# Mixture-of-experts bias folded into row 127 of the first weights, which are stored less their last row

## The edit

Since the channels of a row sum to zero, the product with `w1` is the same with each row of `w1` less row 127, and row 127 is then zero and free. It takes the bias, and channel 127 of the transposed rows is set to 1 once and no longer written. The fourth matmul of the first product goes (78 in all). For this each expert's load now has six DMAs where it had two: 112 and 15 rows of the first weights, row 127 of them broadcast to 112 and 15 partitions of a new tile `e_row` (254 KB), the bias row, and the second weights as before. GpSimd has one more 128x512 subtraction per expert. The bias tiles hold 128 columns where they held 640, with six small bias loads instead of twelve.

```diff
@@ -145,9 +145,11 @@
         w1 = sb("w1", [P, EXP, 2, HID], F32R)
         w2 = sb("w2", [P, EXP, CH, 2, P], F32R)
 
-        eb_raw = [sb(f"eb_raw{l}", [96, HID + P]) for l in range(2)]
-        eb_part = sb("eb_part", [96, HID + P], BF16)
-        eb = [sb(f"eb{l}", [96, HID + P], BF16) for l in range(2)]
+        e_row = sb("e_row", [P, 2, HID])
+
+        eb_raw = [sb(f"eb_raw{l}", [96, P]) for l in range(2)]
+        eb_part = sb("eb_part", [96, P], BF16)
+        eb = [sb(f"eb{l}", [96, P], BF16) for l in range(2)]
 
         stats = sb("stats", [P, 4, 6])
         mv = sb("mv", [P, 4, 2])
...
@@ -292,8 +295,7 @@
 
             for l in range(2):
                 for r in (0, 32, 64):
-                    sp.dma_start(eb_raw[l][r:r + EXP, 0:HID], ins[f"L{l}_ffn_b1"]).then_inc(eb_ld[l], 16)
-                    sp.dma_start(eb_raw[l][r:r + EXP, HID:HID + P], ins[f"L{l}_ffn_b2"]).then_inc(eb_ld[l], 16)
+                    sp.dma_start(eb_raw[l][r:r + EXP, :], ins[f"L{l}_ffn_b2"]).then_inc(eb_ld[l], 16)
 
             def load_expert(l, e):
 
...
@@ -302,7 +304,11 @@
                     sp.wait_ge(e_split, n - 1)
                 if l == 1 and e < 2:
                     sp.wait_ge(S[0]["comb"], 4 * (2 * e + 2))
-                sp.dma_start(e_raw[:, n % 2, 0:HID], ins[f"L{l}_ffn_W1"][e]).then_inc(e_ld[n % 2], 16)
+                first_w, last_row = ins[f"L{l}_ffn_W1"][e], ins[f"L{l}_ffn_W1"][e, P - 1:P, :]
+                for rows in (slice(0, P - 16), slice(P - 16, P - 1)):
+                    sp.dma_start(e_raw[rows, n % 2, 0:HID], first_w[rows, :]).then_inc(e_ld[n % 2], 16)
+                    sp.dma_start(e_row[rows, n % 2, :], last_row.to_broadcast([rows.stop - rows.start, HID])).then_inc(e_ld[n % 2], 16)
+                sp.dma_start(e_raw[P - 1:P, n % 2, 0:HID], ins[f"L{l}_ffn_b1"][e:e + 1, :]).then_inc(e_ld[n % 2], 16)
                 sp.dma_start(e_raw[:, n % 2, HID:2 * HID].rearrange("p (k d) -> p k d", k=CH),
                              ins[f"L{l}_ffn_W2"][e].rearrange("(k p) d -> p k d", p=P)).then_inc(e_ld[n % 2], 16)
 
...
@@ -374,11 +380,14 @@
                 n = l * EXP + e
                 if l == 1 and e == 0:
                     pool.wait_ge(S[0]["g2"], NT)
-                pool.wait_ge(e_ld[n % 2], 32 * (n // 2 + 1))
+                pool.wait_ge(e_ld[n % 2], 96 * (n // 2 + 1))
                 raw = e_raw[:, n % 2, :]
                 jobs = ((w1[:, e, 0, :], w1[:, e, 1, :], raw[:, 0:HID]),
                         (w2[:, e, :, 0, :], w2[:, e, :, 1, :], raw[:, HID:2 * HID].rearrange("p (k d) -> p k d", k=CH)))
-                for hi, _, src in jobs:
+                nc.gpsimd.tensor_tensor(raw[:, 0:HID], raw[:, 0:HID], e_row[:, n % 2, :], ALU.subtract).then_inc(e_diff, 1)
+                for hi, _, src in reversed(jobs):
+                    if src is jobs[0][2]:
+                        pool.wait_ge(e_diff, n + 1)
                     nc.gpsimd.tensor_copy(hi, src).then_inc(e_hi, 1)
                 pool.wait_ge(e_hi, 2 * (n + 1))
                 for hi, lo, src in jobs:
...
@@ -649,8 +658,7 @@
                         pe.wait_ge(s["act"], i - 1)
                     dst = bank[2 + p][:, :]
                     three(dst, (xTh[:, p, :], xTl[:, p, :]),
-                          [w1[:, bass.ds(e, 1), part, :] for part in range(2)], stop=False)
-                    nc.tensor.matmul(dst, pick[:, bass.ds(e, 1), :], eb[l][:, 0:HID], start=False, stop=True).then_inc(s["g1"], 1)
+                          [w1[:, bass.ds(e, 1), part, :] for part in range(2)]).then_inc(s["g1"], 1)
 
                 def turn_h(i, p, again=True):
                     pe.wait_ge(s["act"], i + 1)
...
@@ -672,7 +680,7 @@
                                          skip_group_check=True)
                         nc.tensor.matmul(dst, hTl[:, p, at], w2[:, bass.ds(e, 1), c, 0, :], start=False, stop=False,
                                          skip_group_check=True)
-                    nc.tensor.matmul(dst, pick[:, bass.ds(e, 1), :], eb[l][:, HID:HID + P], start=False, stop=True, skip_group_check=True).then_inc(s["g2"], 1)
+                    nc.tensor.matmul(dst, pick[:, bass.ds(e, 1), :], eb[l][:, :], start=False, stop=True, skip_group_check=True).then_inc(s["g2"], 1)
 
                 pe.wait_ge(e_split, EXP * (l + 1))
                 pe.wait_ge(once["ebias"], 4 * l + 4)
...
@@ -765,7 +773,7 @@
                     act.wait_ge(s["xt"], i + 1)
                     if again:
                         act.wait_ge(s["g1"], i - 1)
-                    nc.scalar.copy(xTh[:, p, :], bank[p][:, 0:P]).then_inc(s["xth"], 1)
+                    nc.scalar.copy(xTh[0:P - 1, p, :], bank[p][0:P - 1, 0:P]).then_inc(s["xth"], 1)
 
                 def activate(i, p, again=True):
                     act.wait_ge(s["g1"], i + 1)
...
@@ -801,7 +809,10 @@
         @block.vector
         def _(dve):
             nc.vector.memset(blank[:, 0:P], 0.0)
-            nc.vector.memset(blank[:, P:ROW], float(NOWHERE)).then_inc(blank_set, 1)
+            nc.vector.memset(blank[:, P:ROW], float(NOWHERE))
+            nc.vector.memset(e_row[:], 0.0).then_inc(blank_set, 1)
+            nc.vector.memset(xTh[:].bitcast(F32), 1.0)
+            nc.vector.memset(xTl[:].bitcast(F32), 0.0)
             nc.vector.memset(mv[:], 1.0)
             nc.vector.memset(ones_b[:], 1.0)
             nc.vector.memset(v[:].rearrange("p a c h d -> p (a c h d)"), 0.0)
...
@@ -850,7 +861,7 @@
                 first, second, third = [slice(32 * k, 32 * k + EXP) for k in range(3)]
                 raw, dst = eb_raw[l], eb[l]
                 if stage == 0:
-                    dve.wait_ge(eb_ld[l], 16 * 6)
+                    dve.wait_ge(eb_ld[l], 16 * 3)
                     nc.vector.tensor_copy(dst[first, :], raw[first, :])
                 if stage > 0 or l > 0:
                     dve.wait_ge(once["ebias"], 4 * l + stage)
...
@@ -1178,7 +1189,7 @@
                 def rows_lo(i, p):
                     dve.wait_ge(s["xth"], i + 1)
                     nc.vector.tensor_copy(dest[:, bass.ds(i, 1)], xin[:, p, P:ROW])
-                    parts_lo(xTl[:, p, :], xTh[:, p, :], bank[p][:, 0:P]).then_inc(s["xtl"], 1)
+                    parts_lo(xTl[0:P - 1, p, :], xTh[0:P - 1, p, :], bank[p][0:P - 1, 0:P]).then_inc(s["xtl"], 1)
 
                 def hidden_lo(i, p):
                     dve.wait_ge(s["hth"], i + 1)
```

More of the change, by code:

```diff
@@ L239, in program @@
         wTc = sem("weights_copied")
+        e_diff = sem("expert_first_weights_less_last_row")
         e_hi = sem("expert_weights_hi")
```

## The program it belongs to

```python
def _ln_t(v, eps=1e-05):
    m = jnp.mean(v, axis=-1, keepdims=True)
    s = jnp.var(v, axis=-1, keepdims=True)
    return (v - m) / jnp.sqrt(s + eps)
...
for e in range(E):                       # E = 8 experts, top 2 of them per token, hidden 512
    h = act(x_flat @ W1[e] + b1[e])      # gelu in layer 0, relu in layer 1
    y = h @ W2[e] + b2[e]
    out = out + combine[:, e:e + 1] * y
...
x = x + _L0_conv_ref(_ln_c(x), ...)      # attention, layer 0
t = t + _L0_ffn_ref(_ln_t(t), ...)       # experts, layer 0
x = x + _L1_conv_ref(_ln_c(x), ...)      # attention, layer 1
t = t + _L1_ffn_ref(_ln_t(t), ...)       # experts, layer 1
```

## Baseline

| | us |
|---|---|
| median of three runs | 697.2 |
| the profiled execution | 694.62, span 692.8 |
| attention of layer 0 and routing, then first tile of the expert loop | to 228.7 |
| expert loop of layer 0 (PE busy 99.40 of the 102 us from 228 to 330, granted clock 0.97) | 228.7 to about 334 |
| attention of layer 1 and routing | about 339 to 570 |
| expert loop of layer 1 (PE busy 99.58 of the 102 us from 570 to 672, granted clock 0.98) | 570.5 to about 675 |
| PE, DVE, ACT, POOL busy in all | 537.4, 408.3, 292.2, 197.5 |

### Its profile

One profiled execution on the slowest core, in us unless ns is written; L12 is line 12 of the kernel. 1 busy time (PEld: TensorE's weight loads), 2 busy tenths in 40 slices (PEclk: granted clock), 3 DMA queues, 4 the chain that ended last, 5 costly groups with the idle time before them and its releaser, 6 DMA issues.

```text
span 692.8 us, 14618 instructions
## 1 busy us (share of the span) xinstructions
PE 537.4 (78%) x4066; PEld 433.8 (63%) x4067; DVE 408.3 (59%) x1610; ACT 292.2 (42%) x936; POOL 197.5 (29%) x210
## 2 busy tenths in 40 slices
PE   1788887979861899999278888978988519999980
PEld 1567766757641687888156676767766407887870
DVE  6556766466675355555466758767455744555545
ACT  1256544434500455555046555635444105555540
POOL 0700012062245133333124100314134442343330
PEclk9999996759855799999799999967677559999995
DMA  7206999921121111111403100011000011111116
GB/s 224 61 1 85 134 141 138 144 69 32 32 51 42 39 43 50 50 45 43 143 10 111 45 1 2 17 31 47 5 11 17 31 42 43 44 52 50 45 33 182
DMA packets 72053, 41.38 MB, mean 60 GB/s; under 512 B 21928, under 2 KB 67677, under 8 KB 71877
## 3 DMA queue, kind: packets, MB, share of 16 engines
q1 hardware_dynamic: 67460, 32.24, 23.6%
q0 software_dynamic: 4544, 8.54, 3.5%
HBM read 21.61 MB, written 19.96 MB: 60 GB/s over the span
## 4 chain that ended last, share of the span: by engine, by line
PE 55%; DVE 17%; DMA 9%; SPq 8%; issue 6%; POOL 3%; ACT 2%; DVEq 0%; POOLq 0%; ACTq 0%
PE bank L671 7%; PE bank L433 6%; PE bank L495 6%; SPq L305 6%; PE bank L660 5%; PE bank L435 4%; PE bank L457 4%; PE bank L434 4%; PE bank L477 4%; DMA e_raw<-L_ffn_W 3%; PE bank L653 3%; DVE xn L972 2%; PE bank L673 2%; PE bank L451 2%; DVE x_tokens L885 2%
## 5 line engine op out<-in xcount | busy, mean ns | idle before, releaser
L729 ACT ACTIVATE probs<-bank,negmax 128x128 f32<-128x128 f32 (+1 forms) x256 | 96.7, 383 | 146.3 <-DVE negmax L1079 146.1
L412 POOL DMA_INDIRECT expert_results<-ysb,dest_i x78 | 76.6, 982 | 149.5 <-DVE ysb L1194 148.3
L1079 DVE TENSOR_REDUCE negmax<-bank 128x2 f32<-128x256 f32 (+1 forms) x128 | 59.3, 463 | 90.3 <-PE bank L457 90.2
L401 POOL DMA_INDIRECT routed_rows<-xn,slots x64 | 61.8, 966 | 176.4 <-DVE slots L1022 161.0
L1030 DVE TENSOR_TENSOR hTl<-bank,hTh 128x512 fp32r<-128x512 f32 x78 | 54.0, 692 | 92.0 <-ACT hTh L781 92.0
L671 PE MATMUL bank<-w,hTh 128*128 x312 | 82.1, 341 | 0.6 <-DVE hTl L1030 0.3
L477 PE MATMUL bank<-cst,probs 128*88 128x128 f32 (+1 forms) x384 | 73.7, 308 | 2.6 <-ACT pT L738 1.4
L774 ACT ACTIVATE work<-bank 128x512 f32<-128x512 f32 x78 | 46.6, 597 | 62.3 <-PE bank L653 62.3
L495 PE MATMUL bank<-pT,v 88*32 88x128 f32 (+1 forms) x768 | 62.3, 304 | 9.7 <-ACT pT L738 9.1
L673 PE MATMUL bank<-w,hTl 128*128 x312 | 69.0, 221 | 0.0
L382 POOL CAST w<-e_raw 128x512 fp32r<-128x512 f32 x32 | 18.8, 617 | 151.6 <-DMA e_raw<-L_ffn_W 151.6
(11 more groups left out here) (174 smaller groups left out, 1274.6 us busy)
## 6 DMA issues: line engine op xcount, KB each, us to landing
routed_rows<-blank SPq DMA_DIRECT2D x3, 2773.5 KB, 23.8
e_raw<-L_ffn_W SPq DMA_DIRECT2D x32, 256.0 KB, 3.2
xin<-routed_rows SPq DMA_DIRECT2D x78, 64.5 KB, 1.8
e_raw<-expert_results SPq DMA_DIRECT2D x8, 256.0 KB, 3.6
work<-expert_results SPq DMA_DIRECT2D x8, 256.0 KB, 5.5
expert_results<-ysb,dest_i POOLq DMA_INDIRECT x78, 2.4
cst<-consts SPq DMA_DIRECT2D x1, 1094.5 KB, 5.3
x_tokens<-x SPq DMA_DIRECT2D x4, 256.0 KB, 5.4
```

The costliest lines, as they stand in the source:

```text
L401: nc.gpsimd.indirect_dma_start(xs_dram, bass.IndirectOffsetOnAxis(slots[:, 2 * n + b, k:k + 1], 0), xn2[:, n % 4, b, k, :], None).then_inc ...
L412: nc.gpsimd.indirect_dma_start(y_dram, bass.IndirectOffsetOnAxis(dest_i[:, p:p + 1], 0), ysb[:, p, :], None, bounds_check=last_result, oob ...
L729: last = nc.scalar.activation(probs[:, U % 2, hg, 0:kw], bank[U % 3][:, hg * kw:(hg + 1) * kw], ACT.Exp, bias=negmax[:, U % 4, hg:hg + 1], ...
L1079: nc.vector.tensor_reduce(negmax[:, U % 4, :], bank[U % 3][:, 0:2 * kw].rearrange("p (g k) -> p g k", g=2), AX.X, ALU.max, negate=True).th ...
```

## Expected

The prediction took TensorE to bound the expert loops and the DMA queue to pace three images in layer 0's attention. It summed 697.2 - 16.5 - 1 + 5 = 684.7 us, with 8 chances in 10 between 677 and 694 us.

## Measured

Change in run time: +1.3%.

The changed kernel is slower by 1.3% or about 9 us (ratio 1.0126, 95% interval 1.0096 to 1.0155). The medians of 20 runs each are 708.1 us after and 703.0 us before (the 697.2 us ahead of the prediction was the median of the first three of these). The profiled execution of the changed kernel took 708.15 us, its span is 706.3 us.

What follows compares the result with a forecast made beforehand.

Steps and rivals of the forecast that it cites:

- GpSimd's added 128x512 subtraction: Both layers: 16 x 1.28 = 20 us of GpSimd time, hidden by early splits and time to clear scatters; counted as nothing.
- The bias matmul on TensorE's path: Expert loops: the bias matmul holds 0.23 us of each 2.42 us tile on TensorE; removing 78 gives 17.9 us.
- The term of 16.5 us: Expert loops: saving from 78 removed bias matmuls, 17.9 us cut to 16.5 because some early tiles wait for rows.
- The added loads behind the three large DMAs: Layer 0's attention: 254 KB more for each of three images, about 2 us each, issues mostly hidden; counted as 5 us added.
- The strongest way to the other side: Layer 0's attention: six blocked DMAs delay stores 8 us per image, TensorE's clock falls; about 712 us. Slower by over 2%: 0.05.
- The 1 us for narrower bias tiles: VectorE on the path: narrower bias tiles save perhaps 1 us.

## Review

### Why the prediction was wrong

The prediction said 684.7 us, 12.5 us below the time before, with a range of 677 to 694 us; the kernel became 1.3% (9 us) slower.

The main cause is GpSimd's added 128x512 subtraction, one per expert. In the prediction it was counted as 20 us of an engine that ends long before its results are needed, so as nothing. This step failed. The kernel before with nothing but such a subtraction of zeros took 2.2% more (interval 1.7 to 2.6%, 15.3 us), and the changed kernel without it took 704.5 us where the kernel before took 710.4 us, ratio 0.9946 (0.9912 to 0.9979).

How it acts is in the trace: GpSimd's results are not late, but while it works on SBUF, many of VectorE's SBUF instructions are held. A 16-element instruction that takes 0.17 us alone took 1.87 us and ended 0.04 us after GpSimd's 1.27 us subtraction, while a VectorE maximum from PSUM kept its 0.51 us beside GpSimd's casts. VectorE lies on the path of attention, so TensorE then waited 3.56 us for it, 2.32 us at the same place before. Its granted clock in the next 6 us was 0.50 (1.2 GHz), after 1.00 ahead of the stall; before, it fell to 0.50 there too. The Trainium skill, TensorE: Matmul & The Clock Gate, section on HAM oscillation, describes such a loop of wait and falling clock for a matmul kernel that waits for data; here the trace shows it with a wait for VectorE. The traces of all eight kernels (before, after and six variants) agree on the place:

| layer 1's attention, us | VectorE busy in it, us |
|---|---|
| with the subtraction: 243.1, 247.7, 249.4 | 157.6, 158.2, 156.5 |
| without: 227.3, 228.7, 230.6, 233.8, 235.0 | 150.2, 148.6, 150.8, 148.0, 149.1 |

The 249.4 us come from an execution that was long by itself, but the other two stand clear of the five too. The same traces give the hold in sum. Take the VectorE instructions of this stage that overlap a cast or subtraction of GpSimd, and from each duration the median of its kind. Those that read SBUF alone are longer by 21.8 to 24.1 us in the three kernels with the subtraction and by 11.4 to 13.7 us in the five without. The difference of the means is 10.2 us, what the eight subtractions there last (8 x 1.28). Those that read PSUM, 16 to 22 in each kernel, are not longer at all (sums within 0.13 us of 0).

The stage grew by about 16 us (means 246.8 and 231.1). TensorE did the same 1469 matmuls in it; they kept it busy for 186.6 us on average with the subtraction and 175.8 us without, and it sat idle for 60.1 and 55.3 us. So about 5 us are added waiting, and about 11 us are matmuls that took longer. The granted clock of this stage was 0.72 to 0.75 in the three kernels with the subtraction and 0.75 to 0.81 in the five without, but it also moves from run to run; in the four traces taken on one chip the two parts are 7 us each. How much of the longer matmuls is the subtraction's doing stays open. It was not tried either whether a GpSimd delay of the same length without use of SBUF is free; 24 empty GpSimd instructions per expert, added for that, delayed it by 0.15 us only. But no instruction of TensorE, VectorE or ScalarE in this stage waited for GpSimd in any trace.

Point by point, the rest:

- The bias matmul on TensorE's path was priced at 0.23 us each. That is right for a tile inside a loop body, which went from 2.42 to 2.19 us. The term of 16.5 us was too large. The kernel before without these matmuls was 1.7% faster (interval 1.1 to 2.3%, 11.9 us), its two loops 5.0 and 5.2 us shorter. At the start of each body of four tiles the time that TensorE spends on its own instructions grew, to a visible wait of about 0.46 us, so a body saves 0.60 us and not 4 x 0.23 = 0.92. That the matmul had covered it is my reading, not measured by itself.
- The added loads behind the three large DMAs that fill `xs_dram` with blank rows were counted as 5 us. The place is right: the reload of image 3's attention outputs came 84.8 us after that of image 0 in the changed kernel and 80.0 us in the one before, 4.8 us, and on one chip 91.1 us with the six loads alone and 84.9 us with two, 6.2 us. The size is not settled. Single traces of kernels with the two old loads per expert differ by up to 9 us in this stretch (80.0, 84.9, 87.8, 89.1 us; with six loads 84.8, 91.1, 93.9), and the times point to a larger size than the traces: with the six loads alone 1.0178 (1.0007 to 1.035), and the changed kernel without the broadcast ones 0.9959 (0.9886 to 1.0033), 1.7% below the changed kernel. The loads may thus cost from under 1% to nearly as much as the subtraction. They are not what made layer 1's attention longer: with them alone it took 230.6 us. The 6.6 us that layer 0's attention was longer in the changed kernel can't be laid to them either: in the kernel with neither the loads nor the subtraction, only the bias matmul gone, this stage took 231.9 us, where it was 224.0 before and 230.6 after.
- The strongest way to the other side was named as six loads blocked one after the other behind a full queue, 24 us. It wasn't the way: only the first of the six was blocked (14.88 us, as before with 14.97), the others were issued in under 0.8 us each.
- The 1 us for narrower bias tiles was not measured by itself.

The terms add up to the result only with the loads as the traces have them: -1.7% for the matmul, +2.2% for the subtraction and 5 to 6 us or +0.8% for the loads give +1.3%, and +1.3% was measured. With the 1.8% that the kernel with the six loads alone was slower by, the sum would be +2.3%. And without the broadcast loads it should be about +0.5%, where -0.4% (-1.1 to +0.3%) was measured. So the agreement is partly luck, as each measured term has an interval of half a per cent or more to either side.

### What to carry to other kernels

An elementwise instruction of GpSimd is not free because GpSimd is idle and its result is early: where VectorE works on SBUF at the same time and lies on the critical path, count its full duration as VectorE's (here 10.2 us held for 8 x 1.28 us), and look whether TensorE's clock then falls in the stall. VectorE instructions that read PSUM were not held here. In the profile this shows beforehand as VectorE instructions of a few elements whose longest time is many times their median, and that end together with one of GpSimd; the kernel before had them already (median 175 ns, longest 1170 ns). And a matmul taken out of a hand-unrolled loop gives back its issue interval only where TensorE isn't held by its own instructions; compare whole loop bodies, not single matmuls.

### What the runs showed that was not expected

- VectorE held by GpSimd: 128x16 instructions of 175 ns median took up to 1871 ns, which is 0.6 us longer than GpSimd's subtraction itself; why the hold starts ahead of it stays open.
- Twenty-four empty GpSimd instructions left a gap of 0.15 us.
- Behind a blank fill only the first of six DMA issues was blocked (14.88 us); the other five took 0.25 to 0.71 us each.
- The median of the kernel before differed by 1% between three series of runs, two of them on different chips (703.0, 710.4 and 708.0 us), and its single runs within a series by up to 3%, so a change of 1% needed many runs or a trace to be told.
